# Four weight staging places, weights split inside the routing groups, and the tail moved into the expert block

**Profiler page.** One profiled execution on the slowest core, in us unless ns is written; L12 is line 12 of the kernel. 1 busy time (PEld: TensorE's weight loads), 2 busy tenths in 40 slices (PEclk: granted clock), 3 DMA queues, 4 the chain that ended last, 5 costly groups with the idle time before them and its releaser, 6 DMA issues. The chain is left out here.

```text
span 590.1 us, 15623 instructions
## 1 busy us (share of the span) xinstructions
PE 430.8 (73%) x4814; PEld 356.3 (60%) x4814; DVE 422.8 (72%) x1100; ACT 318.5 (54%) x571; POOL 329.2 (56%) x322
## 2 busy tenths in 40 slices
PE   5787507447438576569089999999999999992770
PEld 1277506446415254337069999899999999992450
DVE  3679987477795486474458888888888888882377
ACT  3474446665343785543156666766666676670110
POOL 5532211777774777766016667667667668876000
PEclk9797856668568799789689999999999999997695
DMA  8940201221212534478335444554343443110797
GB/s 220 276 111 1 82 10 41 87 90 53 83 54 68 160 110 142 133 167 118 85 64 96 95 86 99 97 93 88 82 85 80 84 88 66 47 37 0 280 360 215
DMA packets 115709, 62.44 MB, mean 106 GB/s; under 512 B 67635, under 2 KB 108817, under 8 KB 114608
## 3 DMA queue, kind: packets, MB, share of 16 engines
q1 hardware_dynamic: 106736, 44.51, 31.6%
q0 software_dynamic: 8896, 16.94, 9.8%
HBM read 24.54 MB, written 24.28 MB: 83 GB/s over the span
## 5 line engine op out<-in xcount | busy, mean ns | idle before, releaser
L1416 POOL DMA_INDIRECT expert_out<-dens,ct x150 | 169.4, 1129 | 95.3 <-issue 64.1
L537 POOL DMA_INDIRECT sorted_rows<-rows,slot x128 | 129.0, 1008 | 69.6 <-issue 47.8
L1359 ACT ACTIVATE xn<-p_nd,vcol 128x256 f32<-128x256 f32 x150 | 69.7, 465 | 55.0 <-PE p_nd L1307 55.0
L1398 DVE SCALAR_TENSOR_TENSOR ex<-p_ga,vup,xn 128x256 f32<-128x256 f32 x150 | 72.1, 481 | 21.5 <-ACT xn L1359 14.0
L1323 PE MATMUL p_cy<-region,rows 128*128 x450 | 86.0, 220 | 0.0
L1324 PE MATMUL p_cy<-region,rows 128*128 x450 | 85.7, 219 | 0.0
L1322 PE MATMUL p_cy<-region,rows 128*128 x450 | 84.2, 220 | 1.9 <-DVE dens L1377 1.9
L1387 DVE SCALAR_TENSOR_TENSOR rows<-ex,rows 128x768 f16<-128x768 f32 x75 | 71.8, 958 | 18.5 <-ACT rows L1349 15.5
L1349 ACT ACTIVATE rows<-ex 128x768 f16<-128x768 f32 x75 | 63.2, 843 | 5.1 <-DVE ex L1398 1.5
L1159 PE MATMUL p_xT<-identh,rows 128*128 128x128 f16 x128 | 14.4, 281 | 62.3 <-DVE rows L872 57.4
L1159 PEld LDWEIGHTS p_xT<-identh,rows 128*128 128x128 f16 x128 | 11.2, 128 | 68.0 <-DVE rows L872 60.5
(11 more groups left out here) (257 smaller groups left out, 1273.7 us busy)
## 6 DMA issues: line engine op xcount, KB each, us to landing
region<-expert_out SPq DMA_DIRECT2D x8, 1024.0 KB, 12.9
wst<-in_L_ffn_We_dram SPq DMA_DIRECT2D x12, 384.0 KB, 3.9
ct<-in_ctx_dram SPq DMA_DIRECT2D x8, 512.0 KB, 6.1
acc<-in_x_dram SPq DMA_DIRECT2D x8, 512.0 KB, 7.4
rows<-rows SPq DMA_DIRECT2D x8, 512.0 KB
out_dram<-acc SPq DMA_DIRECT2D x8, 512.0 KB, 3.2
expert_out<-dens,ct POOLq DMA_INDIRECT x150
wst<-in_L_ffn_We_dram SPq DMA_DIRECT2D x12, 192.0 KB, 4.5
```

The lines of the kernel that those rows point to most:

```text
L537: pool.indirect_dma_start(out=sorted_d, out_offset=bass.IndirectOffsetOnAxis(ap=slot[:, k, j, m:m + 1], axis=0), in_=rows[:, k, j, m, :], ...
L1359: nc.scalar.activation(tgl[:, k, :], p_tg[k][:, 0:S], ACT.Gelu, scale=DOWN, bias=vcol[:, bass.ds(e * (2 * KR) + KR + k, 1)]).then_inc(tgl_ ...
L1398: nc.vector.scalar_tensor_tensor(thid[:, c % R, k, :], p_ta[k][:, 0:S], vup[:, bass.ds(e * (2 * KR) + k, 1)], tgl[:, k, :], ALU.add, ALU.m ...
L1416: pool.indirect_dma_start(out=y_d, out_offset=bass.IndirectOffsetOnAxis(ap=tmeta[:, c, h, 1:2].bitcast(U32), axis=0), in_=tyo[:, c % R, h, ...
```

**Starting point.**

| what | value |
|---|---|
| time, median of 3 runs | 591.91 us (590.33 to 592.28) |
| profiled execution, its own time | 591.86 us |
| profiled execution, span | 590.1 us |
| TensorE busy | 430.8 us (73%) |
| VectorE busy | 422.8 us (72%) |
| ScalarE busy | 318.5 us (54%) |
| GpSimd busy | 329.2 us (56%) |
| expert outputs loaded at the end | 8 loads of 1024 KB |
| results stored at the end | 8 stores of 512 KB |

**Task.**

```python
x = x + _L0_xattn_ref(_layernorm(x), ctx, ctx, w, u)
# _L0_ffn_ref on xf = layernorm(x).reshape(-1, 128):
ys = _geglu(xf @ Ws1 + bs1) @ Ws2 + bs2            # shared FFN, hidden 256
top_val, top_idx = top_k((xf @ Wr + br) / 1.5, 2)  # routing, E = 12
top_w = softmax(top_val)
h = einsum('nd,edh->enh', xf, We1) + be1           # expert, hidden 384
yE = einsum('enh,ehd->end', _geglu(h), We2) + be2
x = x + ys + sum_over_the_two(top_w * yE)          # the kernel computes only the two chosen experts
```

**Modification.** Expert weights get four staging places: the two before, and two in the part of `region` that the split weights don't fill. Each of groups 4 to 7 loads and splits three experts, where groups 4 to 7 took two each before and four were split after the last group. Two of the three splits stand behind the group's gelus, the third behind the next group's normalisation and its fp16 high part. The transposed rows of groups 0 to 5 have places of their own (groups 2 to 5 in `ct`, `dens` and `rcp`), and groups 6 and 7 reuse the first two. Shared FFNs 4 and 5 stand behind the last split. The third block is gone: its work stands at the end of each engine's list in the second, and the sync engine waits for all expert scatters itself before it loads their outputs. Cut to its core:

```diff
+        stage = [wst[:, 0, :], wst[:, 1, :], region[:, E * KW:(E + 1) * KW], region[:, (E + 1) * KW:(E + 2) * KW]]
-            return tuple(range(2 * (g - HALF), 2 * (g - HALF) + 2))
+            return tuple(range(3 * (g - HALF), 3 * (g - HALF) + 3))
 # sync engine, first block
                 def weights(e):
-                    if e >= 2:
-                        sp.wait_ge(wlo_done, e - 1)
+                    if e in (2, 3):
+                        sp.wait_ge(sum_nd, 2 * HB)
+                    elif e >= 4:
+                        sp.wait_ge(wlo_done, e - 3)
...
-                for e in experts(NG):
-                    weights(e)
...
-                for e in experts(NG + 1):
-                    weights(e)
 # ScalarE, outx
-                    if g >= 4:
-                        act.wait_ge(upa_done, 4 * (g - 4) + 2 * h + 2)
-                        act.wait_ge(lgp_done, g - 3)
-                    elif g >= 2:
+                    if g >= 6:
+                        act.wait_ge(upa_done, 4 * (g - 6) + 2 * h + 2)
+                        act.wait_ge(lgp_done, g - 5)
+                    elif g in (2, 3):
                         act.wait_ge(ekvd_done, 2 + HALF)
 # ScalarE, first block
+                high(4)
                 for g in range(HALF, NG):
-                    high(g)
...
                     gelu(act, this, 1, 1)
+                    weights(experts(g)[:2])
...
                         normed(g + 1)
-                    weights(experts(g))
...
+                        high(g + 1)
+                    weights(experts(g)[2:])
...
-                weights(experts(NG))
-                weights(experts(NG + 1))
 # VectorE, first block
                     low(g)
+                    if g > HALF:
+                        weights(experts(g - 1)[2:])
...
-                    weights(experts(g))
...
+                    weights(experts(g)[:2])
+                table()
+                weights(experts(NG - 1)[2:])
                 for n in more:
...
-                weights(experts(NG))
-                weights(experts(NG + 1))
 # end of the expert block (the third block's bodies, moved)
 # sync engine
+                for k in range(W):
+                    sp.wait_ge(t_out[k], 32 * (NT // W))
+                for g in range(NG):
+                    sp.dma_start(ybuf[:, g, :], yg_d[g, :, :]).then_inc(y_in[g], 16)
+                for g in range(NG):
+                    sp.wait_ge(sum_done, g + 1)
+                    sp.dma_start(og_d[g, :, :, :], acc[:, g * J:(g + 1) * J, :]).then_inc(out_done, 16)
 # TensorE
+                pe.wait_ge(thid_done, KR * NT)
+                pe.wait_ge(ty_done, NT)
+                for n in LATE:
+                    ups(pe, n, 0)
+                    ups(pe, n, 1)
+                    downs(pe, n, 0)
+                    downs(pe, n, 1)
 # VectorE
+                due = {(7, 0): 0, (7, 1): 1}
+                for n in LATE:
+                    for h in range(2):
+                        for f in range(KS):
+                            geglu(dve, n, h, f)
+                        if (n, h) in due:
+                            total(due[n, h])
+                    for h in range(2):
+                        addffn(dve, n, h)
+                for g in range(len(due), NG):
+                    total(g)
-        with nc.Block() as block:
...
-                        if h:
-                            total(n - LATE[0])
```

More of the change, by code:

```diff
@@ L140, in xattn_ffn_kernel @@
         wexp = region[:, 0:E * KW].bitcast(F16).rearrange("p (l n) -> p l n", l=2)
+        stage = [wst[:, 0, :], wst[:, 1, :], region[:, E * KW:(E + 1) * KW], region[:, (E + 1) * KW:(E + 2) * KW]]
+        assert (E + 2) * KW <= 2 * TH * C + C * T_LEN
         MC = 512 // T_LEN
@@ L158, in xattn_ffn_kernel @@
         tyo = dens[:, :, :].rearrange("p s n -> p (s n)")[:, 0:R * S].rearrange("p (s h c) -> p s h c", s=R, h=2)
-        xTs = [xT[:, 0], xT[:, 1]] + [ctw[:, n * 2 * H:(n + 1) * 2 * H].bitcast(F16).rearrange(
-            "p (h l n) -> p h l n", h=2, l=2) for n in range(2)]
+        places = [xT[:, 0], xT[:, 1]] + [a[:, n:n + 2 * H].bitcast(F16).rearrange("p (h l n) -> p h l n", h=2, l=2) for a, n in (
+            (ctw, 0), (ctw, 2 * H), (dens[:, :, :].rearrange("p s n -> p (s n)"), 0),
+            (rcp[:, :, :].rearrange("p s n -> p (s n)"), 0))]
+        xTs = places + places[0:2]
         roww = rows[:, :, :, :, :].rearrange("p a j m r -> p (a j m r)")
@@ L216, in xattn_ffn_kernel @@
         parts_in = sem("parts_in")
-        w_ld = [sem(f"w_ld{k}") for k in range(2)]
+        w_ld = [sem(f"w_ld{k}") for k in range(4)]
         pad_out = sem("pad_out")
@@ L318, in up @@
             cols = slice(off + f * P, off + (f + 1) * P)
-            xh, xl = xTs[g % 4][:, h, 0, :], xTs[g % 4][:, h, 1, :]
+            xh, xl = xTs[g][:, h, 0, :], xTs[g][:, h, 1, :]
             nc.tensor.matmul(bank, s1h[:, cols], xh, start=True, stop=False)
@@ L340, in upa, with downs @@
             up((p_a, p_num)[f], 0, g, h, f).then_inc(upa_done, 1)
-        def down(pe, g, h):
+        def downs(pe, g, h):
             pe.wait_ge(hid_done, 4 * g + 2 * h + 2)
@@ L408, in weights @@
                 def weights(e):
-                    if e >= 2:
-                        sp.wait_ge(wlo_done, e - 1)
-                    sp.dma_start(wst[:, e % 2, 0:2 * HR], We1[e, :, :]).then_inc(w_ld[e % 2], 16)
-                    sp.dma_start(wst[:, e % 2, 2 * HR:KW].rearrange("p (k d) -> p k d", k=KR),
-                                 We2[e, :, :].rearrange("(k p) d -> p k d", p=P)).then_inc(w_ld[e % 2], 16)
+                    if e in (2, 3):
+                        sp.wait_ge(sum_nd, 2 * HB)
+                    elif e >= 4:
+                        sp.wait_ge(wlo_done, e - 3)
+                    sp.dma_start(stage[e % 4][:, 0:2 * HR], We1[e, :, :]).then_inc(w_ld[e % 4], 16)
+                    sp.dma_start(stage[e % 4][:, 2 * HR:KW].rearrange("p (k d) -> p k d", k=KR),
+                                 We2[e, :, :].rearrange("(k p) d -> p k d", p=P)).then_inc(w_ld[e % 4], 16)
                 def second(g):
@@ L424, in _ @@
                 for g in range(NG):
-                    if g > HALF:
+                    if g == HALF:
+                        weights(2)
+                        weights(3)
+                    elif g > HALF:
                         for e in experts(g):
-                            weights(e)
+                            if e + 1 < E:
+                                weights(e + 1)
                     second(g)
-                for e in experts(NG):
-                    weights(e)
                 sp.wait_ge(tab_done, 1)
@@ L627, in outx @@
                     act.wait_ge(xTp_done, 2 * g + h + 1)
-                    if g >= 4:
-                        act.wait_ge(upa_done, 4 * (g - 4) + 2 * h + 2)
-                        act.wait_ge(lgp_done, g - 3)
-                    elif g >= 2:
+                    if g >= 6:
+                        act.wait_ge(upa_done, 4 * (g - 6) + 2 * h + 2)
+                        act.wait_ge(lgp_done, g - 5)
+                    elif g in (2, 3):
                         act.wait_ge(ekvd_done, 2 + HALF)
-                    nc.scalar.activation(xTs[g % 4][:, h, :, :], p_xT[:, :, :], ACT.Copy).then_inc(xT_done, 1)
+                    nc.scalar.activation(xTs[g][:, h, :, :], p_xT[:, :, :], ACT.Copy).then_inc(xT_done, 1)
                 def weigh(g):
@@ L646, in weights @@
                     for e in es:
-                        act.wait_ge(w_ld[e % 2], 32 * (e // 2 + 1))
+                        act.wait_ge(w_ld[e % 4], 32 * (e // 4 + 1))
                         if e == 0:
                             act.wait_ge(sum_nd, 2 * HB)
-                        nc.scalar.activation(wexp[:, 0, e * KW:(e + 1) * KW], wst[:, e % 2, :], ACT.Copy,
+                        nc.scalar.activation(wexp[:, 0, e * KW:(e + 1) * KW], stage[e % 4], ACT.Copy,
                                              scale=UP).then_inc(whi_done, 1)
@@ L726, in _ @@
                         normed(g + 1)
-                    weights(experts(g))
[L728 to L733, removed]
-                weights(experts(NG))
-                weights(experts(NG + 1))
+                        high(g + 1)
+                    weights(experts(g)[2:])
+                nc.scalar.preload_act_table_set("gelu_and_others")
+                for n in more:
+                    for h in range(2):
+                        for f in range(KS):
+                            gelu(act, n, h, f)
             @block.vector
@@ L947, in weights @@
                         dve.wait_ge(whi_done, e + 1)
-                        nc.vector.scalar_tensor_tensor(wexp[:, 1, e * KW:(e + 1) * KW], wst[:, e % 2, :], UP,
+                        nc.vector.scalar_tensor_tensor(wexp[:, 1, e * KW:(e + 1) * KW], stage[e % 4], UP,
                                                        wexp[:, 0, e * KW:(e + 1) * KW],
@@ L1098, in _ @@
```

(51 more changed lines are left out.)

**Effect.** Run time went down by 3.2%.

| what | before | changed |
|---|---|---|
| time, median | 591.84 us (590.33 to 592.28, 4 runs) | 572.48 us (571.46 to 574.19, 4 runs) |
| ratio to before | | 0.968 (95% interval 0.9648 to 0.9712) |
| profiled execution, span | 590.1 us | 569.8 us |

A forecast was written before the change was run, and what follows sets the result against it. The prediction took VectorE's splits before the expert block and the scatter drain, then DMA transfers, behind it as the bounds: 591.9 - 7.5 - 6.7 = 577.7 us; it predicted 577.5 us, range 572 to 583.

The forecast's parts named there:

- the stop behind the expert block: Behind the expert block: with the tail inside it a barrier goes, so the output loads start perhaps 1.5 us earlier.
- Weights split earlier: End of the first block: two splits move ahead of the last shared FFNs; VectorE ends at about 284.6, 7.5 us earlier.
- the first join: Between routing and the expert block, where VectorE was said to hold the end; 7.5 us forecast.
- The last row scatter lands at about the same time, so no more than 7.5 us: End of the first block: the last row scatter's landing was expected to cap the gain at 7.5 us.
- the second join: Behind the expert block, where nothing computes while the last expert scatters land; 6.7 us forecast.
- Transfers hold the tail after that: Tail: the wait passes to the DMA engines, 34.2 us of loads and stores plus 1.5 us; gain 6.7 us, not twelve.
- The way to slower: First block: added splits delay gelu, routing and scatters, TensorE spends 15 us more at low clock; about 595 us; slower 0.03.

**Why the prediction was right about the direction, and short by 5 us.**

The forecast was 577.5 us with a range of 572 to 583; the time is 572.48 us. The direction was right, and the range held the time by only 0.5 us at its low end. Two of its steps were mis-sized, both to the low side: the row places, priced at nothing, and the stop behind the expert block. Together they come to more than the 5 us missed, as the splits gave somewhat less by the times than the 7.5 us forecast, and the tail less by the times than in the profiles.

**Main cause.** The kernel got faster because three waits went. One is VectorE's splits of the last experts' weights at the end of the first block. The second is ScalarE's wait, in groups 4, 5 and 7, for a place for the transposed rows. The third is the stop between the last expert scatters and the tail, and with it the two shared FFNs that stood behind it. Per time: with the places alone put back the kernel took 577.18 us beside 572.54 us, so they give 4.6 us; with the tail alone put back it took 580.16 us, and with the tail alone moved 582.36 us beside 591.86 us, so the tail gives 7.7 to 9.5 us by the times, 10.4 us in the profiles; what is left of the 19.4 us, 5.3 to 7.1 us, belongs to the earlier splits. The splits were not run alone; the kernel with tail and splits but without the places (577.18 us) and the one with the tail alone (582.36 us, on another chip) lie 5.2 us apart.

**Weights split earlier: 7.5 us forecast, right in kind and nearly in size.** The forecast said that two splits of 1.2 and 1.4 us would come ahead of the last shared FFNs and VectorE would end at 284.6 us instead of 292.16. With everything of the change but the row places, VectorE ended at 285.11 and the first tile load came 7.0 us earlier than before; by the times the splits give the 5.3 to 7.1 us above.

**The own places of the transposed rows: left out of the sum, 4.6 us.** This is the step that failed at the first join. The forecast doesn't mention the change's row places, and so priced them at nothing. In the kernel before, ScalarE waited 3.54 us in group 4 for the place of group 0, which the shared FFN of that stage still read; with own places it waited 1.45 us. The same wait fell from 3.77 to 1.45 us in group 7 when the places alone were changed, and VectorE's end followed it: 285.11 us with the places put back, 282.11 and 278.80 us in two profiles with own places.

**"The last row scatter lands at about the same time, so no more than 7.5 us": half right.** With a shared FFN taken out of the first block the tiles still could not be loaded before 3.0 us behind GpSimd's last row scatter, that is about 280 us. Such a floor exists, and of four profiles with the changed first block three stood on it (280.38, 280.66 and 281.59 us, against 283.15 in the fourth); but it lies some 4 to 5 us lower than the forecast put it.

**The stop behind the expert block: 1.5 us forecast, 5.7 us measured.** This is the step that failed at the second join. The forecast read the 6.9 us between GpSimd's last scatter and the first load as the scatters' landing, which would stay, and gave the block's end 1.5 us of it. It was the other way round: the load starts 1.22 us behind the last scatter once the tail is in the block, so landing takes little (2.81 us in a second profile of the changed kernel), and with a third block but without GpSimd's closing drain it starts after 1.63 us instead of 6.92. The drain alone was 5.3 us. With the 4.7 us below, the tail gives 10.4 us in the profiles, where 6.7 were forecast. The Trainium skill, page "Perfetto Trace Analysis", section "DMA Instruction — SWDGE (GPSIMD)", states that the recorded end of such a DMA is the end of descriptor generation and not of the data movement. The traces agree that something follows the record, 1.2 us in four kernels, and show that most of the gap had another source.

**Transfers hold the tail after that: right.** The forecast priced 8 MB of loads and 4 MB of stores at 34.2 us of full DMA engines and 1.5 us of start and landing, 35.7 us. Measured from the first load to the end: 36.0 to 36.4 us in the four profiles with the tail in the block (and shared FFNs 6 and 7 alone in it), against 40.9 to 41.1 us in the three with a third block. The six last totals began 8.2 us earlier behind the first load than before, and the end came only 4.7 us earlier behind it, as it came 7.1 us behind VectorE's last total, where it had been 3.6 us. The forecast had warned that the DMA engines would take back much of what the FFNs' removal suggests.

**The way to slower did not occur.** The forecast gave some 595 us if the added splits held up routing, the scatters queued behind them and TensorE spent more time at the low clock. GpSimd's last row scatter came at 275.76 and 276.67 us in two profiles of the changed kernel, before at 276.67, and the mean granted clock was 0.864 and 0.863, before 0.860.

What stays open: the same first block ended VectorE at 278.80 and at 282.11 us in two profiles of the changed kernel. Most of that was there at ScalarE's first copy of group 7, which waits for the landing of group 5's row scatters: 234.47 against 237.12 us. In the later one, loads of expert weights were issued at 233.15 us, while group 5's last scatter was still recorded (until 233.95), and ScalarE started 3.2 us behind that record; in the earlier one the loads were issued at 233.41, behind it (232.95), and it was 1.5 us. That the loads delayed the landing fits; no run moved them. The spans agree all the same (569.7 and 569.8 us), as the earlier profile lost 1.6 us again at the tail, where the loads started 2.8 instead of 1.2 us behind the last scatter, 0.6 us in the expert block and 0.3 us in the transfers. Why the tail's loads started later, the traces don't say.

**What to carry to other kernels.**

When a change gives a buffer a place of its own, look up in the trace who waited for the old place, and follow that wait into the queue that it feeds: some 2 us of ScalarE's wait in a group became 4.6 us at the end. Read the gap at a block's end from its last transfer to the next block's first instruction, and split it by moving the follow-on work into the block, or by leaving a closing step out, before calling it latency. Where compute moves off the critical path, price the transfers that remain; here the last totals began 8.2 us earlier behind the loads, and 4.7 us of it reached the end.

**What the runs showed of the hardware that was not expected.**

- Closing a block behind GpSimd's indirect scatters cost 5.3 us more with its drain than without (6.92 against 1.63 us from the last scatter to the next block's first load). Behind the first block, where GpSimd held the join, closing took only 3.0 us, with the drain (four profiles: 3.03 to 3.05 us). What makes the two differ wasn't tried.
- The landing of a group's row scatters went with the weight loads around it. In the eight profiles ScalarE waited 14 times for the landing of group 4's or 5's last scatter: 1.4 to 2.2 us from the end of its record where the next weight loads were issued behind that end (5 times), 2.9 to 4.0 us where they were issued ahead of it (9 times). No run moved the loads alone.
- The tail's first shared FFN ran its matmuls at a granted clock of 0.50 (1.2 GHz; 0.63 us for 128x512) when it stood behind a TensorE pause of 12.3 us or 6.3 us. Behind a pause of 0.56 us it ran at 1.00 (2.4 GHz; 0.38 us) in four profiles, and in a fifth, of the kernel with three shared FFNs in the tail, at 0.50 for its first 3.4 us. What made the fifth differ is open.
